# A fused encoder layer with routed experts: softmax of the band on ScalarE alone, and a new order of the attention's work

**Trace summary.** One profiled execution on the slowest core, in us unless ns is written; L12 is line 12 of the kernel. 1 busy time (PEld: TensorE's weight loads), 2 busy tenths in 40 slices (PEclk: granted clock), 3 DMA queues, 4 the chain that ended last, 5 costly groups with the idle time before them and its releaser, 6 DMA issues. The chain is left out here.

```text
span 994.3 us, 19686 instructions
## 1 busy us (share of the span) xinstructions
PE 826.4 (83%) x6265; PEld 745.5 (75%) x6265; DVE 562.9 (57%) x1449; ACT 440.2 (44%) x874; POOL 508.5 (51%) x499
## 2 busy tenths in 40 slices
PE   1478999998988979998897872019999999999995
PEld 1377888887877868886786651019999999999995
DVE  1646666766755676656655561814555555555553
ACT  3044565554545545554444442004444444444442
POOL 4354544424354652655343379824565565665653
PEclk9988999999989999998998986559999999999998
DMA  8124555553445563755545659642333323323210
GB/s 182 40 68 139 156 138 140 147 154 95 124 119 141 119 156 85 152 121 129 89 112 103 115 145 262 188 153 42 57 51 56 53 50 57 54 52 54 45 18 1
DMA packets 160339, 103.43 MB, mean 104 GB/s; under 512 B 76754, under 2 KB 148628, under 8 KB 160242
## 3 DMA queue, kind: packets, MB, share of 16 engines
q1 hardware_dynamic: 138786, 66.11, 28.3%
q0 software_dynamic: 20544, 33.70, 15.6%
q10 hardware_dynamic: 912, 2.36, 0.9%
HBM read 52.45 MB, written 51.28 MB: 104 GB/s over the span
## 5 line engine op out<-in xcount | busy, mean ns | idle before, releaser
L1367 POOL DMA_INDIRECT out_rows<-ffn_yw,ffn_pair x71 | 111.9, 1576 | 116.9 <-DMA out_rows<-ffn_yw,ffn_pair 73.4
L1490 PE MATMUL ps_h<-w_in_all,ffn_xT 128*128 (+1 forms) x710 | 144.0, 349 | 0.6 <-issue 0.5
L1490 PEld LDWEIGHTS ps_h<-w_in_all,ffn_xT 128*128 128x128 f32 (+1 forms) x710 | 114.4, 190 | 18.1 <-issue 1.2
L1441 DVE TENSOR_TENSOR ffn_y_part<-ps_y,ffn_out_b 128x192 f32<-128x192 f32 x71 | 25.4, 357 | 131.0 <-PE ps_y L1513 131.0
L1405 ACT ACTIVATE ffn_hT_hi<-ps_hT 128x512 fp32r<-128x512 f32 (+1 forms) x142 | 61.9, 488 | 83.1 <-PE ps_hT L1502 83.1
L1355 POOL DMA_INDIRECT ffn_x<-x_rows,ffn_pair x71 | 74.7, 1052 | 40.1 <-issue 20.7
L1135 PE MATMUL ps_o<-probT,v 128*64 128x128 f32 x768 | 68.0, 302 | 32.4 <-DVE probT L755 27.6
L1513 PE MATMUL ps_y<-w_out,ffn_hT_hi 128*128 x426 | 93.0, 354 | 0.8 <-ACT ffn_hT_hi L1405 0.8
L1397 ACT ACTIVATE ffn_h<-ps_h 128x768 f32<-128x768 f32 x71 | 57.7, 812 | 80.2 <-PE ps_h L1490 80.2
L421 POOL TENSOR_TENSOR up_raw<-up_raw,up_hi 128x768 fp32r<-128x768 f32 (+1 forms) x16 | 29.0, 1815 | 118.2 <-ACT up_hi L572 118.2
L572 ACT ACTIVATE score<-ps_s 128x1024 f32<-128x1024 f32 x64 | 51.9, 811 | 83.2 <-PE ps_s L1110 83.2
(11 more groups left out here) (181 smaller groups left out, 1773.9 us busy)
## 6 DMA issues: line engine op xcount, KB each, us to landing
shear<-score SPq DMA_DIRECT2D x32, 768.0 KB, 4.9
prob<-shear SPq DMA_DIRECT2D x32, 390.0 KB, 4.0
w_in_all<-w_up POOLq DMA_DIRECT2D x8, 1152.0 KB, 14.1
w_out<-in_wout POOLq DMA_DIRECT2D x8, 576.0 KB, 10.6
up_raw<-in_wi SPq DMA_DIRECT2D x8, 384.0 KB
w_up<-up_hi SPq DMA_DIRECT2D x8, 384.0 KB
w_up<-up_raw SPq DMA_DIRECT2D x8, 384.0 KB
w_up<-up_hi SPq DMA_DIRECT2D x16, 192.0 KB
```

Of the source, the lines that this page charges most:

```text
L1367: pool.indirect_dma_start(out, bass.IndirectOffsetOnAxis(ap=token(t), axis=0), yw[t % 3][:], None, bounds_check=T - 1, oob_is_err=False, c ...
L1490: mm = pe.matmul(ps_h[t % 2][:, c0:c1], xT[k][0:n, cx, :], w_in[0:n, bass.ds(e, 1), cw, c0:c1].rearrange("p o f -> p (o f)"), start=i == 0 ...
```

**Starting point.**

| what | value |
|---|---|
| time, median of 3 runs | 996.04 us (995.81 to 996.17) |
| the profiled execution: its own time, its span | 996.03 us, 994.3 us |
| busy in the span: TensorE, VectorE, ScalarE, GpSimd | 826.4, 562.9, 440.2, 508.5 us |
| span from 600 to 640 us: TensorE busy, granted clock | 3.4 us, 0.54 |
| first up projection of the experts' block begins | 668.76 us |
| span from 680 to 994 us: TensorE busy | 303.35 us |
| GpSimd subtracts the maximum (780 columns), mean of 32 | 1512 ns |
| GpSimd makes a low part of w_out (1152 columns), mean of 8 | 2612 ns |
| VectorE multiplies the band by the reciprocal (780 columns) | 0.96 us |

**Computes.**

```python
emb = tok_emb[ids] + seg_emb[segments] + pos_emb
h = layernorm(emb + (graph @ emb) @ dense_w + dense_b) * gamma + beta
x = layernorm(h)
q, k, v = x @ Wq + bq, x @ Wk + bk, x @ Wv + bv          # 12 heads of 64
band[n, d] = q[n] . k[n + d] for d in -32..32, 0 outside the sequence
attn = softmax(pad(band, 65 -> 128 columns with zeros))   # column c, not position c
h = h + (attn @ v) @ Wo + bo
x = layernorm(h)
top2 of 8 experts by x @ router, weights = softmax(top2 values)
h = h + sum over the two experts of weight * (gelu(x @ Wi[e] + bi[e]) @ Wo[e] + bo[e])
```

**Modification.** In the softmax VectorE now writes the negative of max(maximum, 0). ScalarE makes, for each of the 12 heads, one activation with that number as bias and the row's sum accumulated, where before GpSimd subtracted, ScalarE made one activation over all heads and VectorE added them up. The order of the work of every engine in a step is new: place is split in two, its first part ahead of the turned probabilities' eviction and two steps after the choice, its rest and the choice at the end of the step. There are six batches in place of seven, and one step less. The low parts of w_out are made by VectorE, the first four in the last steps and the last four behind the plan of the tiles. w_out is loaded earlier, and of the eight loads of w_in only the first stays in the first block; the others are issued by SyncE in the second.

```diff
 
-BATCHES = ((0, 4), (4, 8), (8, 11), (11, 13), (13, 14), (14, 15), (15, 16))
-
-LAST_STEP = B + 4
...
+BATCHES = ((0, 4), (4, 8), (8, 11), (11, 13), (13, 15), (15, 16))
+
+LAST_STEP = B + 3
...
-RAW_AT = {1 + 7 * i // 4: i for i in range(2 * NE)}
-BATCH_AT = {2 * q1 + 3: b for b, (q0, q1) in enumerate(BATCHES)}
-SCATTER_AT = {s: [] for s in range(LAST_STEP + 1)}
-for n_ in range(B):
-    SCATTER_AT[n_ + 12 if n_ < 16 else n_ + 10 if n_ < 22 else n_ + 8 if n_ < 24 else 32 if n_ < 26 else 33 if n_ < 28 else
-               34 if n_ < 30 else LAST_STEP].append(n_)
-OUT_AT = {32: (0, 1), 33: (2, 3), 34: (4, 5), 35: (6, 7)}
...
+RAW_AT = {2 * i: i for i in range(2 * NE)}
+CHOOSE_AT = {2 * q1 + 3: b for b, (q0, q1) in enumerate(BATCHES)}
+PLACE_AT = {2 * q1 + (5 if q1 < 14 else 3): b for b, (q0, q1) in enumerate(BATCHES)}
+SCATTER_AT = {**{n + 14: (n,) for n in range(14)}, 28: (14, 15), 29: (16, 17), 30: (18, 19), 31: (20, 21), 32: (22, 23),
+              33: (24, 25), 34: (26, 27, 28, 29), 35: (30, 31)}
...
+                if not odd:
+                    if 0 <= q < NP:
+                        store_h2(q)
+                    if p + 3 < NP:
+                        load_graph(p + 3)
+                    if s < B:
+                        write_scores(s)
+                    if s in RAW_AT:
+                        load_raw(RAW_AT[s])
+                    if 0 <= q < NP:
+                        store_x2(q)
+                    if s < B:
+                        read_band(s)
+                else:
+                    if s < B:
+                        write_scores(s)
+                        read_band(s)
+                    if s - 1 in RAW_AT:
+                        store_split(RAW_AT[s - 1])
...
-            def subtract_max(n):
-                pool.wait_ge(max_done, 2 * n + 2)
-                band = prob[:, n % 3, :, 0:BAND]
-                pool.tensor_tensor(band, band, all_heads(band_max0[n % 2]), ALU.subtract).then_inc(sub_done, 1)
...
-            def out_low(e):
-                pool.wait_ge(out_hi, e + 1)
-                pool.tensor_tensor(w_out[:, e, :, D:2 * D], w_out[:, e, :, D:2 * D].bitcast(f32),
-                                   w_out[:, e, :, 0:D].bitcast(f32), ALU.subtract).then_inc(out_split, 1)
...
+                if not odd:
+                    if 0 <= q < NP:
+                        rstd2_(q)
+                    if s < B:
+                        if s + 8 < B:
+                            gather(s + 8)
+                    for n in SCATTER_AT.get(s, ()):
+                        scatter(n)
+                    if s == B:
+                        load_out(NE - 1)
+                        load_up(0)
+                    if a < NP:
+                        rstd0(a)
+                    if s == B - 2:
+                        for e in range(4):
+                            load_out(e)
+                else:
+                    if a < NP:
+                        rstd1_(a)
+                    if s - 1 in RAW_AT:
+                        low_raw(RAW_AT[s - 1])
+                    if a + 1 < NP:
+                        embed(a + 1)
+                    if a < NP:
+                        keep(a)
+                    if s + 8 < B:
+                        gather(s + 8)
+                    for n in SCATTER_AT.get(s, ()):
+                        scatter(n)
+                    if s == B - 1:
+                        for e in range(4, NE - 1):
+                            load_out(e)
...
             def exps(n):
-                act.wait_ge(sub_done, n + 1)
-                band = prob[:, n % 3, :, 0:BAND]
-                act.activation(band, band, ACT.Exp).then_inc(exp_done, 1)
+                act.wait_ge(max_done, 2 * n + 2)
                 if n:
-                    act.wait_ge(norm_done, 5 * n - 1)
-                act.activation(e_zero[:], band_max0[n % 2][:], ACT.Exp, scale=-1.0).then_inc(exp_done, 1)
+                    act.wait_ge(norm_done, 4 * n - 1)
+                act.activation(e_zero[:], band_max0[n % 2][:], ACT.Exp).then_inc(exp_done, 1)
+                for k in range(NH):
+                    band = prob[:, n % 3, k, 0:BAND]
+                    one = act.activation(band, band, ACT.Exp, bias=band_max0[n % 2][:, k:k + 1], accum_out=band_sum[:, k:k + 1])
+                one.then_inc(exp_done, 1)
...
-                    if 0 <= s - 1 < B:
+                    if here and s >= 1:
                         exps(s - 1)
...
+                    if s == B:
+                        out_high(2)
+                        exps(s - 1)
+                    if 1 <= s <= B:
                         fill(s - 1)
...
-                    if s in BATCH_AT:
-                        exp_gap(BATCH_AT[s])
+                    if s == B + 1:
+                        out_high(3)
+                    if s in PLACE_AT:
+                        exp_gap(PLACE_AT[s])
...
-                for e in OUT_AT.get(s, ()):
+                for e in {B - 1: (0, 1), B + 1: (4,), B + 2: (5,), B + 3: (6, 7)}.get(s, ()):
                     out_high(e)
...
-                dve.tensor_scalar(band_max0[n % 2][:], band_max[:], 0.0, None, ALU.max).then_inc(max_done, 1)
+                dve.tensor_scalar(band_max0[n % 2][:], band_max[:], -1.0, 0.0, ALU.mult, ALU.min).then_inc(max_done, 1)
...
-                dve.tensor_reduce(band_sum[:], band, AX.X, ALU.add).then_inc(norm_done, 1)
-                dve.wait_ge(norm_done, 5 * n + 1)
...
+            def place(b, first, rest):
...
+                if first:
+                    dve.wait_ge(rank_mm, b + 1)
+                    op(dve.tensor_tensor(where[:, 0:m], ps_rank[:, 0:m], route[:].unsqueeze(1).broadcast_to([P, m, NE]),
+                                         ALU.add))
+                    dve.tensor_tensor(route[:], ps_rank[:, m, :], route[:], ALU.add).then_inc(rank_free, 1)
+                if not rest:
+                    return
...
+            def out_low(e):
+                dve.wait_ge(out_hi, e + 1)
+                dve.tensor_tensor(w_out[:, e, :, D:2 * D], w_out[:, e, :, D:2 * D].bitcast(f32),
+                                  w_out[:, e, :, 0:D].bitcast(f32), ALU.subtract).then_inc(out_split, 1)
...
+                if s == B:
+                    norm2(q)
+                    turned(t, 1)
+                    out_low(0)
+                    maximum(s - 1)
+                    take_logits(q)
+                    residual2(t)
+                    normalise(s - 1)
+                elif s == B + 1:
+                    turned(t, 1)
+                    choose(CHOOSE_AT[s])
+                    out_low(1)
+                    residual2(t)
+                elif s == B + 2:
+                    place(PLACE_AT[s - 1], True, True)
+                    norm2(q)
+                    out_low(2)
+                    out_low(3)
+                    take_logits(q)
+                elif s == B + 3:
+                    choose(CHOOSE_AT[s])
+                    place(PLACE_AT[s], True, True)
...
-                    if 0 <= s - 1 < B:
-                        maximum(s - 1)
+                    maximum(s - 1)
                     if more:
                         qk(p + 1, 3)
-                    if s in BATCH_AT:
-                        choose(BATCH_AT[s])
+                    if s in PLACE_AT:
+                        place(PLACE_AT[s], True, False)
                     if turn:
                         turned(t, 1)
-                    if 0 <= s - 1 < B:
-                        normalise(s - 1)
+                    normalise(s - 1)
                     if a < NP:
                         x_parts(a)
-                    if here:
-                        values(s, 0)
-                    if s in BATCH_AT:
-                        place(BATCH_AT[s])
+                    values(s, 0)
                     if a < NP:
                         low(a)
                     if turn:
                         residual2(t)
+                    if s in PLACE_AT:
+                        place(PLACE_AT[s], False, True)
+                    if s in CHOOSE_AT:
+                        choose(CHOOSE_AT[s])
...
             step_of(dve.tensor_scalar(row_of[:], row_f[:], float(NOWHERE), None, ALU.min))
+            for e in range(4, NE):
+                out_low(e)
...
+                    if s in PLACE_AT and s < B:
+                        rank(PLACE_AT[s], q)
...
-                    if s in BATCH_AT:
-                        rank(BATCH_AT[s])
...
-                        if s in BATCH_AT:
-                            pe.wait_ge(rank_free, BATCH_AT[s] + 1)
+                        if s in PLACE_AT:
...
+                    if s in PLACE_AT and s > B:
+                        rank(PLACE_AT[s], q)
...
             for t in range(4):
                 load_pair(t)
             sp.dma_start(out_b[:], bass.AP(dram["bo"].tensor, 0, [[0, P], [D, NE], [1, D]])).then_inc(b_ready, 16)
             ready(0)
-            for t in range(4, 16):
+            for t in range(4, 12):
```

(98 more changed lines are left out.)

8 lines of the change are left out of this document (1 added, 7 removed).

**Outcome.** The edit saved 3.8% of the run time.

The changed kernel takes 960.0 us (median of 4 runs, 954.5 to 964.1) against 996.1 us; the ratio is 0.962, with a 95% interval of 0.956 to 0.968. The forecast was 955 us within 938 to 973. The profiled execution took 964.1 us, with a span of 962.3 us; it is the slowest of the four.

The account below looks back on a forecast made before the run. TensorE was taken as busy 90 of 100 us in the attention, with the experts' 325 us unchanged. The sum was 996 - 15 (attention waits) + 3 (late evictions) - 30 (turn) + 1 (loads) = 955 us, range 938 to 973.

Parts of the forecast that it names:

- the turn between the blocks: From the attention's end to the experts' block: splits moved to VectorE and fewer early loads save about 30 us.
- The attention's waits: Attention loop: 33 us of TensorE's waits for VectorE's evictions, read as choice and placing; about half, 15 us, comes back.
- ScalarE's twelve activations: Attention step: 12 activations of 65 columns take ScalarE 3 to 5 us in place of 0.86.
- evictions that come late: Attention: 3 us added for evictions delayed by ScalarE's longer softmax work.
- The forecast's slow case: Activations cost 7 us a step, evictions hold TensorE 1.5 us in each of 32 steps: 1014 us; chance of slower 0.04.
- the wait for the root: Turn between blocks: GpSimd's splits of w_out delay the reciprocal root; VectorE's 15.6 us wait goes.
- the held multiplication: Turn between blocks: one tiny multiplication takes 10.7 us beside GpSimd's splits; 10.5 us comes back.
- the meeting: Barrier between the blocks: scatters share a queue with the weights' loads; with one up load left ahead, 12.5 us comes back.
- splits on VectorE: Turn between blocks: added cost of 5.7 us for four behind the plan and 3 for two ahead of the last logits.
- Loads of w_in beside the first tiles: Start of the experts' block: loads now run beside the first tiles, with 1 us of waits allowed.

**Why the time fell by 36 us.**

The main cause is the new order of the engines' work, in the attention's steps and at the turn between the blocks. With it and the old softmax the kernel takes 941.0 us, 55 us less than the kernel before beside it (ratio 0.943). The new softmax on ScalarE is a loss of 19 us in that order; alone in the old kernel it changes nothing (996.6 us, ratio 0.999). The forecast was 955 us within 938 to 973, and 960.0 us was measured. That it came so near is in part luck: the attention's loop gained more than was forecast, 19.7 us at its last store of scores against 12, and a loss of 12.9 us behind it, which the forecast did not have, took that away again.

- The attention's waits. The forecast read 33 us of TensorE's waits for VectorE as the work of choosing and placing the experts' tokens ahead of an eviction, and took half of it, 15 us, back. This step missed, in size and in mechanism. With the new order and the old softmax the last store of scores comes 34.9 us earlier. The new order without its part on GpSimd and SyncE gives 10.6 us of it; that part alone in the kernel before gives 10.5 us (987.8 us against 999.1 beside it). So a part of the waits that the trace put down to VectorE began on GpSimd. From 120 to 530 us it waited 107.4 us for high parts of weights that ScalarE makes at its step's end, and came late with the reciprocal root, for which VectorE waited 41.0 us, and with the subtraction, for which ScalarE waited 36.3 us. With the new order of GpSimd and SyncE alone the first of these is none and the others are 0.3 and 3.5 us.
- What stays open in the attention. The new order of GpSimd and SyncE moves three things at once, the low parts of the raw weights, the gathers and scatters, and SyncE's reads of the band; none was tried alone. Of the 34.9 us, the other 13.8 appear only with both parts, and whether they are real stays open: each mark is from one execution, equal code gave marks 4.2 us apart, and in the times of the whole kernel the two parts are within their intervals additive. The granted clock goes the same way: from 300 to 400 us 0.95 before, and 1.00 with the new order and the old softmax.
- ScalarE's twelve activations. The forecast gave them 3 to 5 us a step, and they take 4.0; each activation (0.34 us) is followed by a reading of the accumulator (0.19 us), and they overlap. Mis-sized was the term for evictions that come late, 3 us in all: TensorE waits about 1.5 us in every second step for the turned probabilities, 24.3 us in 16 waits. The forecast's slow case had such a wait in every step. Without this softmax the last store comes 15.2 us earlier and the time is 19 us less.
- The turn between the blocks. Forecast: 15.6 us less for the wait for the root, 10.5 for the held multiplication and 12.5 at the meeting, 8.7 us more for splits on VectorE, about 30 us less in all. Measured on the same stretches: 14.2, 11.1 and 8.2 us less and 5.0 more, 28.5 us. The sum was right. The tiny multiplication was read rightly: with the splits back on GpSimd VectorE stands still for 5.25 and 5.32 us beside them. That kernel takes 967.4 us (964.3 to 970.7), against 960.0 (954.5 to 964.1), so moving the splits is worth 7.3 us. The 15.6 us were put down to the splits alone, and that was wrong: with the splits on GpSimd in the new order the wait is not there. Before, 10.9 us of issuing loads, eight scatters and 10.4 us of splits stood between GpSimd's last two roots; with the splits back on GpSimd it was 2.4 us of loads and as many scatters and splits, and the rows to be normalised came later. The scatters' share of the wait at the meeting (13.4 us before, 5.2 after) was not tried alone; the earlier meeting and the loads of w_in moved behind it came together.
- Not foreseen: four loads of w_out are now issued at 535 us, in front of the read of a band. VectorE waits 14.1 us for it and TensorE 12.2 us. With the loads moved back to step 32 the kernel takes 950.7 us, 9.4 us less.
- Loads of w_in beside the first tiles, forecast 1 us of waits. TensorE waits 1.8 us there for gathered rows, and none before. From the first up projection to the end it takes 329.4 us after and 325.5 before. Among the kernels with the same loads it is 326.4 and 326.5 us in two, and 329.1 and 330.2 in two others. In the first 20 us of this stretch the granted clock was 0.78 after and 0.93 before, and 0.90 and 0.92 in the two shorter ones; the cause of that difference was not tried.

The Trainium skill ("SBUF — State Buffer", on who interferes with whom) says that VectorE and GpSimd share a pair of ports as an exclusive lock, and that a VectorE operation with two inputs in SBUF contends with a GpSimd operation that reads SBUF. The trace of the kernel with the splits on GpSimd agrees: a sum of two SBUF inputs over 71 columns took 5.32 us beside 5.18 us of splits.

**What to carry to other kernels.**

When an engine waits for a second one, follow that second engine's own waits before believing its name: here a part of the waits "for VectorE" began in GpSimd's queue. Place each item of a queue behind what its producer finishes early, and put a copy that is ready only at a step's end into the consumer's next step. Work moved to an engine that is half idle still costs when it stands ahead of the evictions that TensorE is about to need, and a bulk load issued one step early can hold up the small read on which the next step hangs.

**What the runs showed of the hardware.**

- An activation with an accumulated sum over 65 columns takes 0.34 us and brings a second instruction of 0.19 us; with overlaps the pair takes 0.33 us, so twelve heads take 4.0 us, against 0.86 us for one activation over all 780 columns.
- While GpSimd ran two splits of 128x1152 back to back (5.2 us), one copy of 8 columns on VectorE took 5.25 us; before the change four splits (10.3 us) held one multiplication of 2 columns for 10.7 us. In all three cases VectorE's instruction is recorded as starting first, by 0.02 to 0.37 us, while GpSimd was still issuing a scatter. The same split takes 2.6 us on GpSimd and 1.3 to 1.36 us on VectorE.
- A read of 390 KB was issued 5 us behind four loads of 576 KB that another queue had issued, and the instruction that needs it began 18.1 us after the issue; with the loads moved away it began 5.4 us after it. From 530 to 562 us the DMA engines were full, at 207 GB/s.
- TensorE's granted clock from 300 to 400 us was 0.95 with 752 products made, 0.98 with 809 after the change, and 1.00, which is the level of 2.4 GHz, with 849 in the new order with the old softmax. No run separates the clock from the stalls.
